# A recommender tower kernel: index broadcasts read from eight copies in memory

## The diff under test

Eight copies of the index array are made in memory, tile by tile, by eight DMAs that SyncE's queue issues after the loads of the first layer's weights, before the broadcasts of the second tile's third and fourth pair. The broadcasts of the third tile and later ones read the copies: each copy serves 16 partitions, and the two rows of a pair lie side by side, 2 KB, where they were two runs of 1 KB. They wait until all copies are made.

```diff
+COPIES = 8
...
+        ids_copies = nc.dram_tensor("ids_copies", (COPIES, tiles, NL, TILE), I32, kind="Internal").ap()
...
+        ids_copied = sem("ids_copied")
...
         def load_spread(queue, n):
             t, pair = divmod(n, LB)
             if n >= SPREADS:
                 queue.wait_ge(onehot_made, (n - SPREADS + 1) * UNITS)
-            queue.dma_start(spread_place(n), looked_ids[2 * pair:2 * pair + 2, t * TILE:(t + 1) * TILE]
-                         .partition_broadcast(P)).then_inc(spread_in[n % SPREADS], 16)
+            if t < 2:
+                queue.dma_start(spread_place(n), looked_ids[2 * pair:2 * pair + 2, t * TILE:(t + 1) * TILE]
+                             .partition_broadcast(P)).then_inc(spread_in[n % SPREADS], 16)
+            else:
+                queue.wait_ge(ids_copied, COPIES * 16)
+                runs = ids_copies[:, t, 2 * pair:2 * pair + 2, :].rearrange("r h s -> r (h s)")
+                queue.dma_start(spread_place(n).rearrange("p h s -> p (h s)"),
+                             runs[:, None, :].to_broadcast([COPIES, P // COPIES, 2 * TILE])).then_inc(spread_in[n % SPREADS], 16)
...
                 sp.dma_start(w1_raw[FIRST[n]:FIRST[n] + r], w1_pairs[0:r, KC * n:KC * n + KC, :]).then_inc(w1_in, 16)
+            for r in range(COPIES):
+                sp.dma_start(ids_copies[r], looked_ids.rearrange("l (t s) -> t l s", t=tiles)).then_inc(ids_copied, 16)
             for t in range(1, tiles):
```

## The computation

```python
e = jnp.stack([tbl_0[ids[:, 0]], ..., tbl_25[ids[:, 25]]], axis=1)      # 2048 x 26 x 128
sd = einsum('bfd,bd->bf', e, dense)
ss = einsum('bfd,bgd->bfg', e, e)
z = concatenate([dense, sd, ss[:, iu, ju]], axis=1)                     # iu < ju
h = concatenate([z, dense], axis=1)
h = maximum(h @ W_top1 + b_top1, 0.0)                                   # 607 -> 512
h = maximum(h @ W_top2 + b_top2, 0.0)                                   # 512 -> 256
y = h @ W_top3
```

## The kernel as it stood

| | |
|---|---|
| time, median of 3 runs | 378.95 us (378.68 to 380.09) |
| the profiled execution: its own time, its span | 380.32 us, 378.5 us |
| TensorE busy (matmul) | 335.1 us, 89% |
| GpSimd busy | 267.1 us, 71% |
| VectorE busy | 215.1 us, 57% |
| ScalarE busy | 124.6 us, 33% |
| queue q1 (hardware), 28.30 MB | 27329 packets, 30.1% of 16 engines |
| queue q0 (the gathers), 16.79 MB | 8192 packets, 16.7% of 16 engines |
| HBM read, written | 38.57 MB, 7.09 MB |

### One profiled run, no edit

One profiled execution on the slowest core, in us unless ns is written; L12 is line 12 of the kernel. 1 busy time (PEld: TensorE's weight loads), 2 busy tenths in 40 slices (PEclk: granted clock), 3 DMA queues, 4 the chain that ended last, 5 costly groups with the idle time before them and its releaser, 6 DMA issues.

```text
span 378.5 us, 14024 instructions
## 1 busy us (share of the span) xinstructions
PE 335.1 (89%) x6260; PEld 313.2 (83%) x6260; DVE 215.1 (57%) x464; ACT 124.6 (33%) x233; POOL 267.2 (71%) x260
## 2 busy tenths in 40 slices
PE   1987677996979997999979999999999989996986
PEld 1876676895879996999869989999999978996875
DVE  3899484853248652694538653893379445852110
ACT  6796201442212341124302343234323332233132
POOL 5777777887777777777777777777777777775000
PEclk9999969998989998799999999999999999999699
DMA  7667494754456413574157523654376326452110
GB/s 254 202 197 230 77 173 109 198 84 117 83 148 143 123 53 80 154 152 111 51 133 174 108 82 85 194 123 91 64 185 149 98 59 172 120 162 90 38 56 0
DMA packets 38614, 46.56 MB, mean 123 GB/s; under 512 B 9738, under 2 KB 32540, under 8 KB 38556
## 3 DMA queue, kind: packets, MB, share of 16 engines
q1 hardware_dynamic: 27329, 28.30, 30.1%
q0 software_dynamic: 8192, 16.79, 16.7%
q10 hardware_dynamic: 3035, 0.59, 0.9%
HBM read 38.57 MB, written 7.09 MB: 121 GB/s over the span
## 4 chain that ended last, share of the span: by engine, by line
PE 46%; POOL 35%; issue 14%; DMA 2%; ACT 2%; POOLq 0%; DVE 0%; SPq 0%; DVEq 0%
POOL rows L432 35%; PE ps_v L474 10%; PE ps_v L476 10%; PE ps_g L505 7%; PE ps_h L520 4%; PE ps_v L488 4%; PE ps_h L521 3%; DMA rows<-in_tbl,idx 1%; PE ps_h L578 1%; PE ps_h L537 1%; PE ps_h L553 1%; PE ps_h L589 1%; DMA rows<-in_small_tables 1%; PE ps_h L574 1%; PE ps_h L560 1%
## 5 line engine op out<-in xcount | busy, mean ns | idle before, releaser
L432 POOL DMA_INDIRECT rows<-in_tbl,idx x256 | 267.0, 1043 | 80.2 <-issue 76.2
L474 PE MATMUL ps_v<-onehot,table_hi 128*128 128x256 f32 x608 | 153.3, 292 | 3.9 <-DVE onehot L905 3.7
L476 PE MATMUL ps_v<-onehot,table_lo 128*128 128x256 f32 x608 | 149.7, 287 | 0.0
L474 PEld LDWEIGHTS ps_v<-onehot,table_hi 128*128 128x128 f32 x608 | 118.9, 196 | 5.5 <-issue 3.4
L476 PEld LDWEIGHTS ps_v<-onehot,table_lo 128*128 128x128 f32 x608 | 119.2, 196 | 0.0
L905 DVE TENSOR_SCALAR onehot<-spread,rown_sb 128x512 fp32r<-128x512 int32 x216 | 96.0, 501 | 13.3 <-PE ps_v L476 10.4
L721 ACT COPY vectors<-ps_v 128x512 f32<-128x512 f32 x70 | 44.2, 648 | 158.2 <-PE ps_v L476 123.4
L505 PE MATMUL ps_g<-vectors 128*32 128x27 f32 x4096 | 57.1, 200 | 18.3 <-issue 17.2
L505 PEld LDWEIGHTS ps_g<-vectors 128*32 128x32 f32 x4096 | 48.4, 116 | 29.0 <-issue 21.3
L905 DVE TENSOR_SCALAR onehot<-staging,rown_sb 128x512 fp32r<-128x512 int32 x96 | 42.4, 497 | 10.5 <-PE ps_v L476 5.3
L947 DVE TENSOR_TENSOR r_lo<-work,r_hi 128x256 fp32r<-128x256 f32 x28 | 11.9, 426 | 59.3 <-ACT r_hi L750 47.8
(11 more groups left out here) (75 smaller groups left out, 303.9 us busy)
## 6 DMA issues: line engine op xcount, KB each, us to landing
grams_out<-work SPq DMA_DIRECT2D x7, 864.0 KB, 4.5
spread<-in_looked_ids SPq DMA_DIRECT2D x23, 256.0 KB
rows<-in_tbl,idx POOLq DMA_INDIRECT x256
staging<-in_looked_ids SPq DMA_DIRECT2D x12, 256.0 KB
staging<-in_small_tables SPq DMA_DIRECT2D x5, 512.0 KB, 4.7
work<-in_small_tables SPq DMA_DIRECT2D x3, 512.0 KB
rows<-in_small_tables SPq DMA_DIRECT2D x2, 512.0 KB, 4.1
half_grams_out<-work SPq DMA_DIRECT2D x2, 432.0 KB, 2.7
```

Of the source, the lines that this page charges most:

```text
L432: nc.gpsimd.indirect_dma_start(rows[u][:, v, :], None, tables[f], bass.IndirectOffsetOnAxis(ap=idx[:, t, u, f:f + 1], axis=0),).then_inc(r ...
L474: nc.tensor.matmul(to, table_hi[:, l, chunk, :], a, start=chunk == 0 and h == 0, stop=False, skip_group_check=True)
L476: last = nc.tensor.matmul(to, table_lo[:, l, chunk, :], a, start=False, stop=chunk == CHUNKS - 1, skip_group_check=True)
```

## A guess before measuring

The prediction took GpSimd's chain of gathers as the bound: 378.95 us + 0 for the broadcasts + 0 to 0.5 us for copies = 379.1 us, between 377.6 and 380.6 us.

## Measured

About level: a run takes 0.44% more time than it did.

| | before | after |
|---|---|---|
| median of 20 runs each | 378.16 us (374.99 to 381.35) | 379.26 us (377.46 to 381.38) |
| ratio after to before | | 1.0044, 95% interval 1.0024 to 1.0063 |
| the same on another chip | 377.51 us (17 runs) | 378.40 us (12 runs); 1.0034, 1.0002 to 1.0066 |
| span of the profiled execution | 378.5 us | 376.9 us |

The kernel became slower by 0.34% to 0.44%, 1.3 to 1.7 us. The one traced execution after happens to be shorter than the one before, so the sign cannot be read from this pair: executions of one kernel spread over 4 to 6 us, and only many of them together order the kernels. What the traces can tell is where engines waited.

What follows compares the result with a forecast made beforehand.

Steps and rivals of the forecast that it cites:

- no change beyond half a per cent: Sign of the whole kernel's time: within 0.5% chance 0.77, faster by over 0.5% 0.10, slower by over 0.5% 0.13.
- GpSimd's chain of gathers bounds the kernel.: GpSimd: 256 gathers busy 267.0 us plus 80.2 us before them, 347 of 378.5 us; a tail of some 30 us follows.
- The new broadcasts halve packets, and nobody waits for them.: Broadcasts from the third tile on: same bytes, half the packets, perhaps ending earlier, but off the bounding path; 0 us.
- Copies: 3 to 5 us of issue, one-hots later by 0 to 3 us.: SyncE's queue, second tile: eight copies delay the broadcast from 50.50 to about 55 us; one-hots at 61.09 us move 0 to 3 us.
- TensorE's delay is made up by the third tile, GpSimd being some ten us ahead; 0 to 0.5 us.: Second to third tile: GpSimd's buffers put it some ten us ahead, absorbing TensorE's delay; copies add 0 to 0.5 us.
- Long gathers are VectorE's doing and stay.: Gathers over the usual 0.94 us, longest 3.65 us, fall on VectorE's one-hots, not put down to DMA traffic; change leaves them.

## Afterwards

### Why the prediction held in its number and missed in a step

The forecast was 379.1 us and no change beyond half a per cent, and 379.26 us came out, with a loss of 0.44% (0.24% to 0.63%), 0.34% on a second chip.

The nearness of the time is in part luck. The forecast stood on 378.95 us, the median of three runs of the kernel before; twenty runs give 378.16 us. It started 0.8 us too high and allowed 0.15 us for the change, where the medians differ by 1.1 us.

**The main cause.** Nothing is gained, because GpSimd's chain of gathers sets the end and the new broadcasts do not shorten it: with the copies laid out beforehand, so that nothing is copied or held up, the ratio is 0.9999 (0.9973 to 1.0025). What is lost comes with the making of the copies. They stand in SyncE's queue ahead of the second tile's third and fourth index broadcast and take 5.86 us to issue, and the third pair's one-hots start at 66.63 us and not at 61.09 us. With the copies still laid out beforehand and those two broadcasts held to about 60 us by a wait, the ratio is 1.0033 (1.0004 to 1.0062), as much as the whole change on the two chips (1.0034 and 1.0044). So a hold-up is enough for a loss of this size. The intervals of 0.9999 and 1.0033 overlap, so each is weak by itself; what is clear of noise is the enlarged form: the two broadcasts held to 69 us, with no copy made, 1.0171 (1.0120 to 1.0222), and 24 copies ahead of them 1.0155 (1.0108 to 1.0202). But the enlarged form works in another way: there TensorE waited 9.3 us and 3.0 us for the late one-hots. In the changed kernel it waited 0.7 us for one-hots in that tile (0.9 us before), and with the hold to 60 us not at all. What grew instead is the gap without a shown cause in its products: 1.43 us before, 2.32 us in the changed kernel, 4.41 us (old broadcasts) and 4.87 us (new ones) with the hold to 60 us. The first of the two held broadcasts lands near 65.3 us there, while the products run.

**"GpSimd's chain of gathers bounds the kernel."** True in the trace before: gathers and the short gaps ahead of them fill 347 of 378.5 us. But TensorE is only a few microseconds away from being the bound itself, and the forecast left it out. From 95 to 345 us it waited for rows 1.5 us before, and 2.9 us for the last ones, from 346.8 us on: it keeps pace with GpSimd, and little more.

**"The new broadcasts halve packets, and nobody waits for them."** Half missed. Nobody waits for them, but they do more than the forecast saw: with them the unexplained gaps in TensorE's products from 95 to 345 us are 2.1 to 2.9 us in all five traces that have them, and 7.6 to 11.9 us in all six that have the old ones, and the granted clock from 80 to 160 us is 1.00 in the five and 0.91 to 0.96 in the six. Those 6 to 7 us of TensorE's time turn into waits for gathered rows (1.5 us before, 9.4 us after), as GpSimd's gathers did not become quicker. That is why a real gain is worth nothing in the time: alone it measures 0.9999.

**"Copies: 3 to 5 us of issue, one-hots later by 0 to 3 us."** Too small: 5.86 us of issue and 5.5 us later.

**"TensorE's delay is made up by the third tile, GpSimd being some ten us ahead; 0 to 0.5 us."** This is the step that missed, by its size: the term measures 1.3 to 1.7 us. No row was given for the ten microseconds; the trace before has them for the fourth tile. There TensorE's transposes of the third tile's first half, whose buffer GpSimd fills next, are done at 125.76 us, and GpSimd comes to it at 135.84 us:

```profile
125.16 0.60 PE L488 MATMUL ps_v<-eye_sb,rows 128*128 128x128 f32 x4
...
135.84 0.94 POOL L432 DMA_INDIRECT rows<-in_tbl,idx  x1 [0.30 <-issue]
```

In the changed kernel these are 121.40 us and 134.60 us, so that there TensorE's delay is in fact made up. The new broadcasts, which the forecast had counted as zero, go with that: the five traces that have them show these transposes done at 120.6 to 123.1 us. With the old broadcasts it was not made up. A hold-up to 60 us by a wait put the same transposes at 132.67 us, GpSimd stood 1.67 us for them, TensorE was still behind at the end, and the kernel lost 1.01% (0.62% to 1.40%), 3.8 us; the same hold-up with the new broadcasts loses 0.33%. That the new broadcasts save the change from such a loss does not follow: eight copies with the old broadcasts, the change without its second half, measured 1.0016 (0.9985 to 1.0046). There the same transposes were done at 130.12 us, and the gap in the products of the second tile was 2.77 us and not 4.41 us. Its interval and the 1.0062 to 1.0140 of the hold-up without copies do not meet, though the one-hots start within 2 us of each other. Why they differ was not found.

**"Long gathers are VectorE's doing and stay."** They stay: 267.0 us of gathers before, 265.9 us after. In the trace after, the gathers of 2.27 us and 2.08 us lie under VectorE's subtraction and one-hots from 72.78 to 77.7 us, beside 0.94 us for most others. The Trainium skill's page "SBUF — State Buffer", section "SBUF: two separate sides", says that VectorE and GpSimd share a port pair by an exclusive lock, which VectorE takes in a two-port mode or with two inputs in SBUF, and that the loser blocks. The trace agrees in place for these two, of which the first began under the subtraction, with its two inputs; under the one-hots from 66.63 to 69.96 us gathers took only 1.25 us and 1.19 us. No run took the overlap away.

**What stays open.** It is not seen on which path the last 1.3 to 1.7 us reach the end. The traces of the five kernels with new broadcasts show GpSimd going from gather to gather without a break after the start, and TensorE with 7 to 9 us of waits for rows. One rival is left untested: the hold-up may only shift how gathers fall on VectorE's instructions. In the traces of these five, the span follows the sum of the gathers: 264.3 us of gathers and a span of 374.2 us with the copies laid out beforehand, 264.4 and 375.9 us with the hold-up added, 265.9 and 376.9 us, 267.1 and 378.1 us in the changed kernel's two, 266.2 and 377.4 us with its copies behind the two broadcasts; the kernel before has 267.0 and 378.5 us. One trace of each cannot tell whether a kernel has longer gathers as a rule. Whether the copies' traffic adds to the hold-up at eight copies is not settled either: with the copies behind the two broadcasts the ratio is 1.0023 (0.9996 to 1.0049). At 24 copies it does cost, 1.0104 (1.0051 to 1.0156) with the one-hots hardly late.

### What to carry to other kernels

Before calling a delay off the critical path, read how closely the second engine follows the first: here TensorE waited for rows 1.5 us in 250 us, and a hold-up that put it 4.6 us behind in the second of eight tiles cost 3.8 us (though eight copies, which put it 3.7 us behind, measured 0.16%). Read also whom a late transfer delays: here VectorE waited for it, but TensorE did not wait for VectorE; it stood still in the same stretch for no cause that the wait rows show. In the order of an issuing queue, setup transfers stand better behind the loads that someone is about to wait for; with eight copies that was worth too little to measure (1.0023 beside 1.0044), with 24 the ratio fell from 1.0155 to 1.0104. And a change that makes a transfer cheaper may free an engine that isn't the bound; look for it in that engine's gaps and in the wait that grows in their place.

### What the hardware showed that was not expected

- TensorE's gaps without a shown cause go with the DMA load. In the products of the second tile, 256 short matmuls took 4.7 us before (61.28 to 66.00 us), 6.2 us with eight copies in flight (63.44 to 69.60 us) and 11.5 us with 24 copies behind the broadcasts (62.06 to 73.52 us); with the long hold-up and no copies 4.7 us (61.17 to 65.87 us). With the hold-up to 60 us and no copies they took 8.2 us (62.32 to 70.55 us) and, with the new broadcasts behind it, 8.8 us (62.45 to 71.28 us): the two held broadcasts, 512 KB, had just been issued. From the third tile on 1 KB runs from one source gave 7.6 to 11.9 us of gaps, 2 KB runs from eight sources 2.1 to 2.9 us; run length and number of sources were not tried apart.
- These gaps end behind a block of instructions. The page counts 49 packets and 0.80 MB on a queue of the kind "instruction", 16 KB a packet. In the second tile's products such a packet landed at 63.87 us and the gap ended at 65.31 us before, at 67.13 and 68.78 us after, and at 68.20 and 69.60 us with the hold-up to 60 us; the gap stands ahead of the same matmul, the 204th of 256, in all three. In the six traces with old broadcasts, all 22 gaps of over 2 us from 95 to 205 us end 1.25 to 1.52 us behind the end of such a packet. That the block is late because the data transfers crowd it is not shown by any run here. By the Trainium skill's page "Runtime: NRT & Kernel Launch", section "Instruction fetch mechanics", engines refill their instructions in blocks of 16 KiB through a DMA queue, mostly hidden. The packet size agrees with it; if the block is what ends these gaps, up to 4.9 us of it were not hidden here.
- 256 KB in runs of 1 KB cost the hardware queue more than in runs of 2 KB: over the span 30.1% of 16 engines for 28.30 MB before, 25.3% for the same 28.30 MB with new broadcasts and no copies made.
- The granted clock fell while TensorE was at rest: with the long hold-up it did nothing from 70 to 75 us and the granted clock there was 0.50, the 1.2 GHz level.
